# Pairwise-interaction tower on eight cores: fewer tall steps, more flat ones, and a denser lending to GpSimd

## The chip, the cores and the metric

The program runs on all 8 NeuronCores of one Trainium2 chip, each core on 256 of the 2048 rows of the batch, with no exchange between the cores. The metric is the device time of one execution, in microseconds (us), on the slowest core. Lower is better.

## The reference, cut to what matters

Each row of the batch has 32 integer ids, one per table; every id picks a row of 64 numbers. For each of the 496 pairs i < j of the 32 picked vectors there is a 64 x 64 matrix W of its own, and the pair's output is the sum over e of (x_i W)_e (x_j)_e. These 496 numbers and 16 dense ones go through a small network (512 to 512 to 256 to 1).

```python
idx_i, idx_j = np.triu_indices(F, k=1)           # F = 32, D = 64
xi, xj = x[:, idx_i, :], x[:, idx_j, :]
left = jnp.einsum('bpd,pde->bpe', xi, W)
out = jnp.sum(left * xj, axis=-1)                 # 496 numbers a row
h = jnp.concatenate([z, dense_ctx], axis=1)
h = jnp.maximum(h @ W_top1 + b_top1, 0.0)
h = jnp.maximum(h @ W_top2 + b_top2, 0.0)
y = h @ W_top3
```

## The kernel before, in words

**Gather and transposition.** GpSimd (POOL) issues 64 indirect transfers, one for each table and each of the two blocks t of 128 rows (L295 to L300). As they land, TensorE (PE) transposes pairs of fields (L437), and ScalarE (ACT) copies the results to `x` (L323). SyncE (SP) has by then issued the loads of W, of the layer weights and of the dense numbers (L269 to L279). All this is over some 84 us into the profiled execution, and after it comes the stage that the change touches.

**Cells and steps.** The 496 pairs are cut into cells of 16 pairs. There are 24 "row" cells, 4 "square" cells, 2 "next" cells and an "own" cell. The stage is a list of 62 steps (`STEPS`, L77 to L84), and every engine walks this list in order. There are two kinds of step, both with 1024 products a partition.

- A **flat** step does one cell for one block t: rows of the batch on partitions. PE computes `left` = x W into PSUM (`left_flat`, L447 to L465). VectorE (DVE) multiplies it by the other field's values into one of 4 `flat` buffers (`multiply_flat`, L369 to L395). The 16 sums over 64 products are then shared out: ACT takes 8 pairs, each with one activation of 64 elements that accumulates its sum into `z` (`add_up`, L325 to L331); POOL halves the other 8 pairs twice (L306, L309), and DVE ends their sums with a reduction (`end_sums`, L403 to L407), 5 steps later in its own order.
- A **tall** step does half a cell for both blocks: the 128 results of two pairs of fields on partitions, 256 rows of the batch along the free dimension. PE computes `left` (`left_tall`, L467 to L477), DVE multiplies by `x` into one of 8 `tall` buffers (`multiply_tall`, L397 to L401), and PE itself makes the sums, with matmuls against a matrix of ones (`sum_tall`, L479 to L492), two tall steps at a time (a turn) and at least 5 steps late. ACT and POOL do nothing for it, unless it is **lent**: then ACT copies `left` from PSUM to `lent` (`copy_left`, L333 to L339) and POOL does the multiplication (L311 to L317) in place of DVE.

N_TALL = 16 of the row cells are tall. So 32 steps are tall and 30 flat, at even places from 0 to 58, with tall steps between and at the end. `LENT` (L116) lends tall steps 0, 4, ..., 24, seven in all. They stand at steps 1, 9, 17, ..., 49.

**What sets the order.** PE's results go round NLEFT = 3 slots of PSUM, so PE starts step k only when the product (or, for a lent step, ACT's copy) of three steps before has been read out (L515 to L521). DVE starts a flat step only when ACT and DVE have summed the flat step that is four flat steps older (L373 to L375). ACT's order in the loop (L341 to L353) is: the copy of step k+1 if that step is lent, then the 8 sums of step k if it is flat, then, at a few steps, copies of results to `zT`.

```python
for k in range(NSTEP):                       # ScalarE
    if k + 1 in LENT:
        copy_left(k + 1)
    if STEPS[k][0] == "flat":
        add_up(k)
```

**From sums to the network.** The 512 inputs of layer 1 are 4 chunks of 128, two from tall cells and two from flat cells. A chunk of tall sums stands in `sum_ps`, already transposed, and ACT copies it to `zT` (L353, L357); a chunk of flat sums is transposed by PE (`turn_z`, L494 to L504) and copied (L349, L355). After the last step PE does layer 1 for two chunks (L508), turns the last flat chunk (L503), makes the last tall sums (L489), and does layer 1 for the two chunks left, layer 2 (L553) and the output (L557, L559).

Of the kernel before, what the change touches and what calls it, by code (L numbers as in the profile page):

```python
# [13 lines left out]
P = 128  # L14
# [48 lines left out]

N_TALL = 16
CHUNK_CELLS = P // 16
TALL_CELLS = ROW_CELLS[:N_TALL]
FLAT_CELLS = ROW_CELLS[N_TALL:] + OTHER_CELLS + [("own",)]
W_CELLS = FLAT_CELLS[:-1] + TALL_CELLS  # L70
NTALL, NFLAT = 2 * N_TALL, TB * len(FLAT_CELLS)
TALL_CHUNKS = N_TALL // CHUNK_CELLS
FLAT_CHUNKS = NCH - TALL_CHUNKS
NSTEP = NTALL + NFLAT

# [27 lines left out]
NLEFT = 3  # L103
# [9 lines left out]

CAREFUL = 2

LENT = [AT["tall", n] for n in range(0, NTALL - 4, 4)]  # L116
H1_SLOT = (NSTEP - 5) % NLEFT


# [33 lines left out]

SUMS_AT = {AT["tall", NTALL // TALL_CHUNKS * (c + 1) - 1] + SUM_LAG: c for c in range(TALL_CHUNKS - 1)}
Z_FLAT_AT = {AT["flat", CHUNK_CELLS * (c + 1) - 1, TB - 1] + END_LAG + NLEFT + 1: c for c in range(FLAT_CHUNKS - 1)}


def build():  # L160
# [14 lines left out]
    with ExitStack() as ctx:  # L175
# [12 lines left out]
        tall = sb("tall", [P, NTALLS, 2 * BANK])  # L188
        lent = sb("lent", [P, NLENTS, 2 * BANK])
        z = sb("z", [P, TB, FLAT_CHUNKS, P])  # L190
        zT = sb("zT", [P, NCH, TB, P])
        w1 = sb("w1_sb", [P, NCH, H1])
        w2 = sb("w2_sb", [P, K1, H2])
# [22 lines left out]
        ident_zeroed = sem("ident_zeroed")  # L216
        ident_ready = sem("ident_ready")
        picks_ready = sem("picks_ready")
        x_in_psum = sem("x_in_psum")
        x_ready = sem("x_ready")  # L220
        left_done = sem("left_done")
# [35 lines left out]
        def halves(h):  # L257
            return slice(h * D, (h + 1) * D)

        def z_place(k):  # L260

            _, c, t = STEPS[k]
            return t, c // CHUNK_CELLS, 16 * (c % CHUNK_CELLS)

        block = ctx.enter_context(nc.Block())

# [52 lines left out]
        @block.scalar  # L319
        def _(act):  # L320
            for i, (t, m) in enumerate(ARRIVALS):
                act.wait_ge(x_in_psum, i + 1)
                nc.scalar.activation(x[:, m, t, :], x_ps[:, i % K1, :], ACT.Copy).then_inc(x_ready, 1)  # L323

            def add_up(k):  # L325
                t, c, at = z_place(k)
                act.wait_ge(prod_ready, dve_before(k) + 1)
                for r in range(ACT_PAIRS):
                    pair = flat_products(k)[:, r * D:(r + 1) * D]
                    last = nc.scalar.activation(pair, pair, ACT.Copy, accum_out=z[:, t, c, at + r:at + r + 1])  # L330
                last.then_inc(summed_by_act, 1)  # L331

            def copy_left(k):  # L333
                n = lent_before(k)
                act.wait_ge(left_done, k + 1)
                if n >= NLENTS:
                    act.wait_ge(lent_ready, n - NLENTS + 1)
                nc.scalar.activation(lent[:, n % NLENTS, :].rearrange("p (h c) -> p h c", h=2), left_at(k),  # L338
                                     ACT.Copy).then_inc(lent_copied, 1)  # L339

            for k in range(NSTEP):  # L341
# [4 lines that stand above are left out]
                if k in Z_FLAT_AT:  # L346
                    c = Z_FLAT_AT[k]
                    act.wait_ge(z_in_psum, c + 1)
                    nc.scalar.activation(zT[:, TALL_CHUNKS + c, :, :], z_ps, ACT.Copy).then_inc(z_ready, 1)  # L349
                if k in SUMS_AT:  # L350
                    c = SUMS_AT[k]
                    act.wait_ge(tall_summed, NTALL // TALL_CHUNKS * (c + 1) // TURN)
                    nc.scalar.activation(zT[:, c, :, :], sum_ps[:, :, :], ACT.Copy).then_inc(sums_ready, 1)  # L353
            act.wait_ge(z_in_psum, FLAT_CHUNKS)
            nc.scalar.activation(zT[:, NCH - 1, :, :], z_ps, ACT.Copy).then_inc(z_ready, 1)  # L355
            act.wait_ge(tall_summed, NTALL // TURN)
            nc.scalar.activation(zT[:, TALL_CHUNKS - 1, :, :], sum_ps[:, :, :], ACT.Copy).then_inc(sums_ready, 1)  # L357
            act.wait_ge(top_loaded, 16 * N_TOP)
            act.wait_ge(h1_in_psum, 1)
            for q in range(K1 // 2):  # L360
                nc.scalar.activation(h1T[:, q, :], h1_ps[:, q, :], ACT.Relu, bias=b1[:, q:q + 1]).then_inc(h1_by_act, 1)
            act.wait_ge(h2_in_psum, 1)
            nc.scalar.activation(h2T[:, 0, :], h2_ps[:, 0, :], ACT.Relu, bias=b2[:, 0:1]).then_inc(h2_by_act, 1)  # L363
            act.wait_ge(y_in_psum, 1)
            nc.scalar.activation(y_sb[:, :], y_ps, ACT.Copy).then_inc(y_ready, 1)  # L365

        @block.vector
        def _(dve):
            def multiply_flat(k):  # L369
                _, c, t = STEPS[k]  # L370
                s = FLAT_CELLS[c]
                n = flat_before(k)
                if n >= NFLATS:  # L373
                    dve.wait_ge(summed_by_act, n - NFLATS + 1)
                    dve.wait_ge(summed_by_dve, n - NFLATS + 1)  # L375
                fields = rows[:, t, :, :]
                if s[0] == "row":
                    right = fields[:, 2 * s[2]:2 * (s[2] + GROUP), :].rearrange("p f d -> p (f d)")
                    right = right.unsqueeze(1).broadcast_to([P, 2, BANK])
                    factors, out = left_at(k), flat_products(k).rearrange("p (h c) -> p h c", h=2)  # L380
                elif s[0] == "square":
                    right = fields[:, 2 * s[2]:2 * (s[2] + 2), :].rearrange("p f d -> p (f d)")
                    right = right.unsqueeze(1).broadcast_to([P, 4, BANK // 2])
                    factors = left_at(k).rearrange("p h (m c) -> p (h m) c", m=2)
                    out = flat_products(k).rearrange("p (h c) -> p h c", h=4)
                elif s[0] == "next":
                    right = fields.rearrange("p (j f) d -> p j (f d)", f=4)[:, s[1]:s[1] + 4, 2 * D:4 * D]
                    right = right.unsqueeze(1).broadcast_to([P, 2, 4, 2 * D])
                    factors = left_at(k).rearrange("p h (m c) -> p h m c", m=4)
                    out = flat_products(k).rearrange("p (h m c) -> p h m c", h=2, m=4)  # L390
                else:
                    right = fields.rearrange("p (j f) d -> p j (f d)", f=4)[:, :, D:3 * D].rearrange("p j (h d) -> p h j d", h=2)
                    factors = left_at(k).rearrange("p h (j d) -> p h j d", d=D)
                    out = flat_products(k).rearrange("p (h j d) -> p h j d", h=2, d=D)
                nc.vector.tensor_tensor(out, factors, right, ALU.mult).then_inc(prod_ready, 1)  # L395
# [5 lines left out]
                nc.vector.tensor_tensor(tall_products(n), left_at(k), tall_right(n), ALU.mult).then_inc(prod_ready, 1)  # L401

            def end_sums(k):  # L403
                t, c, at = z_place(k)
                dve.wait_ge(quartered, flat_before(k) + 1)
                pairs = flat_products(k).rearrange("p (r d) -> p r d", d=D)[:, ACT_PAIRS:, 0:D // 4]
                nc.vector.tensor_reduce(z[:, t, c, at + ACT_PAIRS:at + 16], pairs, AXIS.X, ALU.add).then_inc(summed_by_dve, 1)  # L407

            for k in range(NSTEP):
                if k not in LENT:  # L410
# [18 lines left out]
        def _(pe):  # L429
# [49 lines left out]
            def sum_tall(n):  # L479
# [1 line left out]
                last_step = AT["tall", n + TURN - 1]  # L481
                pe.wait_ge(prod_ready, dve_before(last_step + 1))
                pe.wait_ge(lent_ready, lent_before(last_step + 1))
                if n and n % (NTALL // TALL_CHUNKS) == 0:
                    pe.wait_ge(sums_ready, n * TALL_CHUNKS // NTALL)
                for i in range(n, n + TURN):
                    s = i % (NTALL // TALL_CHUNKS)
                    for g in range(4):
                        last = nc.tensor.matmul(sum_ps[32 * g:32 * (g + 1), :, :].rearrange("p t n -> p (t n)"),  # L489
                                                picks[:, 30 - 2 * s:62 - 2 * s], tall[:, i % NTALLS, g * ROWS:(g + 1) * ROWS],  # L490
                                                start=s == 0, stop=s == NTALL // TALL_CHUNKS - 1)
                last.then_inc(tall_summed, 1)  # L492

            def turn_z(c):  # L494
                steps = TB * min(CHUNK_CELLS * (c + 1), len(FLAT_CELLS))
                pe.wait_ge(summed_by_act, steps)
                pe.wait_ge(summed_by_dve, steps)
                if c == FLAT_CHUNKS - 1:
# [15 lines left out]
            for k in range(NSTEP):  # L514
# [13 lines left out]
                if given + TURN <= NTALL and AT["tall", given + TURN - 1] <= k - SUM_LAG:  # L528
                    sum_tall(given)
                    given += TURN  # L530
            pe.wait_ge(prod_ready, dve_before(NSTEP - 3))
            pe.wait_ge(top_loaded, 16 * N_TOP)
            for c in range(TALL_CHUNKS - 1):
# [30 lines left out]
def z_order():  # L564

    out = []
    for c in range(TALL_CHUNKS):
        for g in range(4):
            for s in range(NTALL // TALL_CHUNKS):
                m, a = tall_twins(c * NTALL // TALL_CHUNKS + s)  # L570
                out += [(2 * m + g // 2, 2 * (a + g % 2) + i) for i in range(2)]
    for s in FLAT_CELLS:
        out += cell_pairs(s)
    return out

# [33 lines left out]
```

## Time and profile before

| | |
|---|---|
| median of 3 runs | 187.98 us (187.21 to 188.06) |
| the profiled execution, its own time | 187.15 us |
| its span on the slowest core (core 3) | 185.6 us |
| spans of cores 0 to 7 | 182.9, 185.3, 182.7, 185.6, 182.3, 180.1, 182.3, 180.9 us |
| busy in the span: PE, ACT, DVE, POOL | 106.1, 78.4, 70.9, 112.9 us |
| instructions | 3051 |

The span runs from the first to the last instruction on core 3; 1.6 us of the execution's own time lie around it. Busy time of the whole span says little, as the first 84 us are the gather. A duration is that of one instruction from start to end; where instructions of one engine follow each other closely, the step from start to start (the pitch) is shorter than the duration and is what the engine's throughput goes by. A matmul of 32-bit numbers stands as two records in the trace.

### The profile page before, as it was taken

What the parts mean: (1) busy time and instruction counts of PE and PEld (TensorE: products, weight loads), DVE (VectorE), ACT (ScalarE), POOL (GpSimd) and SP (SyncE); (2) the same over time, 40 slices, a digit from 0 to 9 for tenths busy, and PEclk for the clock granted to TensorE, in tenths of its full rate; (3) what the DMA queues carried; (4) which work ended last, traced back from release to release, by engine and by line L of the source; (5) the groups of instructions that cost most, each with busy time, mean ns of one, the idle gap of its engine ahead of it and who ended that gap; (6) DMA issues with size and microseconds to landing.
All of it is one profiled execution on the core that took longest, in us unless ns stands there. A gap on an engine that the chain in (4) does not pass through costs nothing.

```text
span 185.6 us, 3051 instructions; the slowest of 8 cores (180.1 to 185.6 us)
## 1 busy us (share of the span) xinstructions
PE 106.1 (57%) x856; PEld 66.8 (36%) x856; DVE 70.9 (38%) x88; ACT 78.4 (42%) x528; POOL 112.9 (61%) x140
## 2 busy tenths in 40 slices
PE   0001111031111111114646999999999999999995
PEld 0000000010000000001524555555676778887682
DVE  0000000000000000000209898999999798978011
ACT  0022111021111111010009998989898989854111
POOL 4777777777877777840207695959595958622000
PEclk9999999999999999999999999999999999999999
DMA  4999999931111111110000000000000000000000
GB/s 35 265 303 319 332 317 312 321 113 28 28 28 26 23 28 30 28 21 0 0 0 4 0 2 5 0 0 2 4 0 4 2 7 0 5 0 0 4 0 0
DMA packets 5506, 12.04 MB, mean 65 GB/s; under 512 B 2161, under 2 KB 2162, under 8 KB 5362
## 3 DMA queue, kind: packets, MB, share of 16 engines
q1 hardware_dynamic: 3442, 9.76, 16.8%
q0 software_dynamic: 2048, 2.10, 5.8%
q8 instruction: 7, 0.11, 0.2%
q14 instruction: 9, 0.07, 0.1%
HBM read 11.85 MB, written 0.00 MB: 64 GB/s over the span
## 4 chain that ended last, share of the span: by engine, by line
another core or an unknown queue 51%; PE 44%; DVE 2%; issue 1%; ACT 0%; DVEq 0%; ACTq 0%
PE left L475 15%; PE left L462 12%; PE side L489 9%; PE left L508 4%; PE left L455 2%; PE left L553 2%; DVE flat L395 1%; DVE tall L401 1%; PE left L557 0%; PE side L503 0%; ACT h2T L363 0%; PE left L559 0%; ACT y_sb L365 0%; DVEq L411 0%
## 5 line engine op out<-in xcount | busy, mean ns | idle before, releaser
L395 DVE TENSOR_TENSOR flat<-left,rows 128x1024 f32<-128x1024 f32 x30 | 36.5, 1217 | 100.3 <-remote 95.9
L297 POOL DMA_INDIRECT rows<-tbl,ids_sb x64 | 60.6, 946 | 18.6 <-issue 17.0
L330 ACT ACTIVATE flat<-flat 128x64 f32<-128x64 f32 x240 | 57.5, 245 | 5.1 <-DVE flat L395 5.1
L437 PE MATMUL side<-ident,rows 128*128 128x128 f32 x32 | 14.3, 447 | 69.2 <-DMA rows<-tbl,ids_sb 48.5
L330 ACT ACTIVATION_READ_ACCUMULATOR flat<-flat 128x1 f32 x240 | 45.7, 191 | 0.0
L475 PE MATMUL left<-x,w 64*128 64x256 f32 x248 | 34.5, 399 | 7.1 <-DVE flat L395 4.0
L306 POOL TENSOR_TENSOR flat<-flat 128x256 f32<-128x256 f32 x30 | 21.9, 730 | 23.8 <-DVE flat L395 23.7
L323 ACT ACTIVATE x<-side 128x128 f32<-128x128 f32 x32 | 8.9, 277 | 60.8 <-PE side L437 39.5
L437 PEld LDWEIGHTS side<-ident,rows 128*128 128x128 f32 x32 | 5.8, 182 | 77.4 <-issue 77.4
L462 PE MATMUL left<-w,x 64*128 64x512 f32 (+2 forms) x192 | 31.4, 438 | 0.8 <-ACT x L323 0.7
L475 PEld LDWEIGHTS left<-x,w 64*128 64x128 f32 x248 | 23.2, 191 | 20.3 <-issue 18.7
L401 DVE TENSOR_TENSOR tall<-left,x 128x1024 f32<-128x1024 f32 x24 | 29.2, 1218 | 1.2 <-PE left L475 0.7
L316 POOL TENSOR_TENSOR tall<-lent,x 128x1024 f32<-128x1024 f32 x7 | 16.6, 2374 | 7.3 <-ACT lent L338 7.3
L462 PEld LDWEIGHTS left<-w,x 64*128 64x128 f32 x192 | 16.8, 192 | 4.3 <-issue 3.0
L489 PE MATMUL side<-tall,picks 128*32 128x256 f32 x256 | 16.9, 385 | 0.0
L309 POOL TENSOR_TENSOR flat<-flat 128x128 f32<-128x128 f32 x30 | 13.7, 457 | 4.6 <-POOL flat L306 0.5
L338 ACT ACTIVATE lent<-left 128x1024 f32<-128x1024 f32 x7 | 7.2, 1023 | 14.2 <-remote 13.2
L489 PEld LDWEIGHTS side<-tall,picks 128*32 128x32 f32 x256 | 6.8, 109 | 9.6 <-issue 6.4
L407 DVE TENSOR_REDUCE z<-flat 128x8 f32<-128x128 f32 x30 | 8.2, 276 | 0.0
L508 PE MATMUL left<-zT,w_sb 128*128 128x256 f32 x32 | 7.4, 386 | 0.0
L323 ACT ACT_TABLE_LOAD x1 | 1.3, 1283 | 13.0 <-issue 13.0
L508 PEld LDWEIGHTS left<-zT,w_sb 128*128 128x128 f32 x32 | 5.9, 190 | 1.5 <-issue 0.7
(31 smaller groups left out, 26.2 us busy)
## 6 DMA issues: line engine op xcount, KB each, us to landing
w<-w_cross SPq DMA_DIRECT2D x15, 512.0 KB, 6.8
rows<-tbl,ids_sb POOLq DMA_INDIRECT x64
w_sb<-w SPq DMA_DIRECT2D x1, 1024.0 KB
w_sb<-w SPq DMA_DIRECT2D x1, 512.0 KB
w_own_sb<-w_own SPq DMA_DIRECT2D x1, 256.0 KB
ids_sb<-ids SPq DMA_DIRECT2D x1, 32.0 KB, 1.8
z<-dense SPq DMA_DIRECT2D x1, 16.0 KB
w_sb<-w SPq DMA_DIRECT2D x1, 1.0 KB
```

Source lines behind the costliest of these rows:

```text
L297: pool.indirect_dma_start(rows[:, t, f, :], None, tables[f], bass.IndirectOffsetOnAxis(ap=ids[:, t, f:f + 1], axis=0),).then_inc(rows_load ...
L306: nc.gpsimd.tensor_tensor(pairs[:, :, 0:D // 2], pairs[:, :, 0:D // 2], pairs[:, :, D // 2:D], ALU.add).then_inc(halved, 1)
L309: nc.gpsimd.tensor_tensor(pairs[:, :, 0:D // 4], pairs[:, :, 0:D // 4], pairs[:, :, D // 4:D // 2], ALU.add).then_inc(quartered, 1)
L316: nc.gpsimd.tensor_tensor(tall_products(n), lent[:, lent_before(k) % NLENTS, :].rearrange("p (h c) -> p h c", h=2), tall_right(n), ALU.mul ...
L330: last = nc.scalar.activation(pair, pair, ACT.Copy, accum_out=z[:, t, c, at + r:at + r + 1])
L395: nc.vector.tensor_tensor(out, factors, right, ALU.mult).then_inc(prod_ready, 1)
L401: nc.vector.tensor_tensor(tall_products(n), left_at(k), tall_right(n), ALU.mult).then_inc(prod_ready, 1)
L437: nc.tensor.transpose(x_ps[:, i % K1, :], pair, ident[:, :]).then_inc(x_in_psum, 1)
L462: last = nc.tensor.matmul(at[:, h, col:col + 2 * n * D], x[halves(h), m, t, :], w[halves(h), c, col:col + 2 * n * D], start=True, stop=True)
L475: last = nc.tensor.matmul(left_at(k)[:, h, u * ROWS:(u + 1) * ROWS], w[halves(h), i, col:col + P], x[halves(h), m, :, :].rearrange("p t n ...
L489: last = nc.tensor.matmul(sum_ps[32 * g:32 * (g + 1), :, :].rearrange("p t n -> p (t n)"), picks[:, 30 - 2 * s:62 - 2 * s], tall[:, i % NT ...
L508: got = nc.tensor.matmul(h1_ps[:, q, :], w1[:, c, q * P:(q + 1) * P], zT[:, c, :, :].rearrange("p t n -> p (t n)"), start=first and q % 2 ...
```

## The change

N_TALL goes from 16 to 14. So 28 steps are tall and 34 flat, and two row cells that were tall become flat ones. They are the first two in the list of flat cells (flat cells 0 and 1), so steps 0, 1, 3 and 5 are theirs. The flat places are now 0, 1, 3, 5, 7, 8, 10, 12, 14, 15 and so on with period 7, up to 58. Lent are tall steps 0, 3, ..., 21: eight, at steps 2, 9, 16, ..., 51, so every seventh step, each with two flat steps directly ahead of it.

The second chunk of tall sums would have room for 32 pairs more. The 32 sums of the two flat cells go there: ACT and DVE write them to a new tile `z_extra` (128 x 2 x 4 x 32) in place of `z`. It is set to zero once by DVE as its first instruction, and eight matmuls on PE (`turn_extra`, two blocks by four column groups) add it, transposed by the identity, to `sum_ps`, after the turn that sums tall steps 18 and 19. What was written for 16 cells in the indices of chunks is now written with CHUNK_STEPS = 16 tall steps a chunk; the weights of layer 1 are put in the new order on the host.

```diff
-N_TALL = 16
+N_TALL = 14
-TALL_CHUNKS = N_TALL // CHUNK_CELLS
+TALL_CHUNKS = -(-N_TALL // CHUNK_CELLS)
+CHUNK_STEPS = 2 * CHUNK_CELLS
+NEXTRA = TALL_CHUNKS * CHUNK_CELLS - N_TALL
+EXTRA_AT = 32 - 4 * NEXTRA
...
-LENT = [AT["tall", n] for n in range(0, NTALL - 4, 4)]
+LENT = [AT["tall", n] for n in range(0, NTALL - 4, 3)]
...
-SUMS_AT = {AT["tall", NTALL // TALL_CHUNKS * (c + 1) - 1] + SUM_LAG: c for c in range(TALL_CHUNKS - 1)}
-Z_FLAT_AT = {AT["flat", CHUNK_CELLS * (c + 1) - 1, TB - 1] + END_LAG + NLEFT + 1: c for c in range(FLAT_CHUNKS - 1)}
+SUMS_AT = {AT["tall", CHUNK_STEPS * (c + 1) - 1] + SUM_LAG: c for c in range(TALL_CHUNKS - 1)}
+Z_FLAT_AT = {AT["flat", NEXTRA + CHUNK_CELLS * (c + 1) - 1, TB - 1] + END_LAG + NLEFT + 1: c for c in range(FLAT_CHUNKS - 1)}
...
-        def z_place(k):
+        def sums_place(k):
 
             _, c, t = STEPS[k]
-            return t, c // CHUNK_CELLS, 16 * (c % CHUNK_CELLS)
+            if c < NEXTRA:
+                return z_extra[:, t, :, EXTRA_AT + 4 * c:EXTRA_AT + 4 * (c + 1)]
+            c -= NEXTRA
+            at = 16 * (c % CHUNK_CELLS)
+            return z[:, t, c // CHUNK_CELLS, at:at + 16].rearrange("p (a b) -> p a b", b=4)
...
             def add_up(k):
-                t, c, at = z_place(k)
+                if flat_before(k) == 0:
+                    act.wait_ge(extra_zeroed, 1)
...
         @block.vector
         def _(dve):
+            nc.vector.memset(z_extra[:, :, :, :], 0.0).then_inc(extra_zeroed, 1)
...
+            def turn_extra():
+
+                pe.wait_ge(summed_by_act, TB * NEXTRA)
+                pe.wait_ge(summed_by_dve, TB * NEXTRA)
+                for t in range(TB):
+                    for g in range(4):
+                        nc.tensor.matmul(sum_ps[32 * g:32 * (g + 1), t, :], z_extra[:, t, g, :], ident[:, :], start=False, stop=False)
...
                     sum_tall(given)
                     given += TURN
+                    if given == NTALL - CHUNK_STEPS // 2:
+                        turn_extra()
```

## Rows read from the trace of the kernel before

**Rows 1.** The chain that ended last, by line, core 3.
```profile
by line: another core or an unknown queue 51.1%; PE left L475 15.2%; PE left L462 11.9%; PE side L489 8.6%; PE left L508 3.9%; PE left L455 2.0%; PE left L553 1.7%; DVE flat L395 1.3%; issue 0.9%; DVE tall L401 0.7%; PE left L557 0.3%; PE s
```

**Rows 2.** Busy time in eight steps: stretch, length, PE, PEld, DVE, ACT, POOL, granted clock.
```profile
113.70:123.20 9.50, 9.50 (x83) 5.30 (x82) 8.87 (x13) 8.77 (x67) 6.99 (x10) 1.00 0.01 3
```

**Rows 3.** The chain in order of time: start, us, what.
```profile
108.91 1.06 PE left L475 x8
109.98 0.86 PE left L462 x4
...
111.70 1.00 PE left L462 x4
112.70 1.00 PE side L489 x16
```

**Rows 4.** Timeline of ACT: start, us, engine, line, operation, out<-in.
```profile
133.94 1.03 ACT L338 ACTIVATE lent<-left 128x1024 f32<-128x1024 f32 x1 [0.18 <-PE left L475]
134.86 0.25 ACT L330 ACTIVATE flat<-flat 128x64 f32<-128x64 f32 x1
...
140.59 0.36 ACT L353 ACTIVATE zT<-side 128x256 f32<-128x256 f32 x1
```

**Rows 5.** The timeline: ACT's first instruction of the stage and its last waits and sums.
```profile
97.07 1.02 ACT L338 ACTIVATE lent<-left 128x1024 f32<-128x1024 f32 x1 [13.17 <-remote]
...
163.20 0.26 ACT L330 ACTIVATE flat<-flat 128x64 f32<-128x64 f32 x1 [0.44 <-DVE flat L395]
...
166.96 0.26 ACT L330 ACTIVATE flat<-flat 128x64 f32<-128x64 f32 x1 [1.74 <-DVE flat L395]
...
168.79 0.19 ACT L330 ACTIVATION_READ_ACCUMULATOR flat<-flat 128x1 f32 x1
```

**Rows 6.** Who waited for whom from 97 to 186 us: total, times, longest.
```profile
ACT flat L330 <- DVE flat L395: 5.1, 8, 1.7
ACT lent L338 <- PE left L475: 1.0, 5, 0.3
```

**Rows 7.** Timeline of DVE.
```profile
100.54 1.22 DVE L401 TENSOR_TENSOR tall<-left,x 128x1024 f32<-128x1024 f32 x1
101.67 0.28 DVE L407 TENSOR_REDUCE z<-flat 128x8 f32<-128x128 f32 x1
101.87 1.22 DVE L395 TENSOR_TENSOR flat<-left,rows 128x1024 f32<-128x1024 f32 x1
```

**Rows 8.** Timeline of POOL.
```profile
106.96 2.38 POOL L316 TENSOR_TENSOR tall<-lent,x 128x1024 f32<-128x1024 f32 x1
109.29 0.74 POOL L306 TENSOR_TENSOR flat<-flat 128x256 f32<-128x256 f32 x1
110.17 0.46 POOL L309 TENSOR_TENSOR flat<-flat 128x128 f32<-128x128 f32 x1
110.58 0.73 POOL L306 TENSOR_TENSOR flat<-flat 128x256 f32<-128x256 f32 x1
```

**Rows 9.** The start of the stage, from the timeline.
```profile
88.29 1.23 DVE L395 TENSOR_TENSOR flat<-left,rows 128x1024 f32<-128x1024 f32 x1 [88.29 <-remote]
89.76 2.08 PE L475 MATMUL left<-x,w 64*128 64x256 f32 x8 [3.43 <-DVE flat L395]
97.14 1.23 DVE L395 TENSOR_TENSOR flat<-left,rows 128x1024 f32<-128x1024 f32 x1 [7.63 <-remote]
98.24 1.14 PE L475 MATMUL left<-x,w 64*128 64x256 f32 x8 [3.16 <-ACT lent L338]
```

**Rows 10.** The same copy on core 0 and core 6, from their timelines.
```profile
94.12 1.02 ACT L338 ACTIVATE lent<-left 128x1024 f32<-128x1024 f32 x1 [7.29 <-PE left L475]
...
92.36 1.02 ACT L338 ACTIVATE lent<-left 128x1024 f32<-128x1024 f32 x1 [6.20 <-PE left L475]
```

**Rows 11.** The chain in order of time, after the last step.
```profile
169.27 3.65 PE left L508 x16
172.92 0.22 PE side L503 x2
```

More of the change, by code:

```diff
@@ L190, in build @@
         z = sb("z", [P, TB, FLAT_CHUNKS, P])
+        z_extra = sb("z_extra", [P, TB, 4, 32])
         zT = sb("zT", [P, NCH, TB, P])
@@ L218, in build @@
         picks_ready = sem("picks_ready")
+        extra_zeroed = sem("extra_zeroed")
         x_in_psum = sem("x_in_psum")
@@ L329, in add_up @@
                     pair = flat_products(k)[:, r * D:(r + 1) * D]
-                    last = nc.scalar.activation(pair, pair, ACT.Copy, accum_out=z[:, t, c, at + r:at + r + 1])
+                    last = nc.scalar.activation(pair, pair, ACT.Copy, accum_out=sums_place(k)[:, r // 4, r % 4:r % 4 + 1])
                 last.then_inc(summed_by_act, 1)
@@ L351, in _ @@
                     c = SUMS_AT[k]
-                    act.wait_ge(tall_summed, NTALL // TALL_CHUNKS * (c + 1) // TURN)
+                    act.wait_ge(tall_summed, CHUNK_STEPS * (c + 1) // TURN)
                     nc.scalar.activation(zT[:, c, :, :], sum_ps[:, :, :], ACT.Copy).then_inc(sums_ready, 1)
@@ L403, in end_sums @@
             def end_sums(k):
-                t, c, at = z_place(k)
+                if flat_before(k) == 0:
+                    dve.wait_ge(extra_zeroed, 1)
                 dve.wait_ge(quartered, flat_before(k) + 1)
-                pairs = flat_products(k).rearrange("p (r d) -> p r d", d=D)[:, ACT_PAIRS:, 0:D // 4]
-                nc.vector.tensor_reduce(z[:, t, c, at + ACT_PAIRS:at + 16], pairs, AXIS.X, ALU.add).then_inc(summed_by_dve, 1)
+                pairs = flat_products(k).rearrange("p (a b d) -> p a b d", b=4, d=D)[:, ACT_PAIRS // 4:, :, 0:D // 4]
+                nc.vector.tensor_reduce(sums_place(k)[:, ACT_PAIRS // 4:, :], pairs, AXIS.X, ALU.add).then_inc(summed_by_dve, 1)
             for k in range(NSTEP):
@@ L483, in sum_tall @@
                 pe.wait_ge(lent_ready, lent_before(last_step + 1))
-                if n and n % (NTALL // TALL_CHUNKS) == 0:
-                    pe.wait_ge(sums_ready, n * TALL_CHUNKS // NTALL)
+                if n and n % CHUNK_STEPS == 0:
+                    pe.wait_ge(sums_ready, n // CHUNK_STEPS)
                 for i in range(n, n + TURN):
-                    s = i % (NTALL // TALL_CHUNKS)
+                    s = i % CHUNK_STEPS
                     for g in range(4):
@@ L490, in sum_tall @@
                                                 picks[:, 30 - 2 * s:62 - 2 * s], tall[:, i % NTALLS, g * ROWS:(g + 1) * ROWS],
-                                                start=s == 0, stop=s == NTALL // TALL_CHUNKS - 1)
+                                                start=s == 0, stop=i + 1 in (CHUNK_STEPS, NTALL))
                 last.then_inc(tall_summed, 1)
+            def turn_extra():
[4 more added lines that the diff above has]
+                        nc.tensor.matmul(sum_ps[32 * g:32 * (g + 1), t, :], z_extra[:, t, g, :], ident[:, :], start=False, stop=False)
             def turn_z(c):
-                steps = TB * min(CHUNK_CELLS * (c + 1), len(FLAT_CELLS))
+                steps = TB * min(NEXTRA + CHUNK_CELLS * (c + 1), len(FLAT_CELLS))
                 pe.wait_ge(summed_by_act, steps)
@@ L568, in z_order @@
         for g in range(4):
-            for s in range(NTALL // TALL_CHUNKS):
-                m, a = tall_twins(c * NTALL // TALL_CHUNKS + s)
+            for n in range(c * CHUNK_STEPS, min((c + 1) * CHUNK_STEPS, NTALL)):
+                m, a = tall_twins(n)
                 out += [(2 * m + g // 2, 2 * (a + g % 2) + i) for i in range(2)]
-    for s in FLAT_CELLS:
+            if c == TALL_CHUNKS - 1:
+                for s in FLAT_CELLS[:NEXTRA]:
+                    out += cell_pairs(s)[4 * g:4 * (g + 1)]
+    for s in FLAT_CELLS[NEXTRA:]:
         out += cell_pairs(s)
```

## The prediction

> **What bounds the kernel now.** I read the chain of waits first, then busy time by stretch, then the timelines of the engines. The chain's first half is the gather, which the change leaves alone; nearly all the rest is PE: the left matmuls, the sums of the tall steps, layer 1 [rows 1]. In a stretch of eight steps (four flat, four tall, one of them lent) PE is busy for the whole 9.50 us, DVE for 8.87, ACT for 8.77, POOL for 6.99 [rows 2]. So PE sets the pace, at 9.50 / 8 = 1.19 us a step, but ACT and DVE stand right behind it. What the reader is to see: an edit that moves work from PE to ACT has under 1 us in eight steps to spend.
>
> **Prices, per engine.**
> - PE: a left step repeats every 0.86 us; the step before a turn of sums takes up to 1.00, the turn 1.00, the step behind it 1.06 [rows 3]. From the whole stretch: 9.50 - 8 x 0.86 = 2.62 for two turns, so 1.31 us a turn with its edges.
> - ACT: between two copies stand 24 sums, from 134.86 to 140.59, so 0.239 us each, and a flat step costs 8 x 0.239 = 1.91. A lent copy takes 134.86 - 133.94 = 0.92 to the next start; a zT copy 0.36 [rows 4].
> - DVE: 1.13 us a multiplication, 0.20 a reduction, from start to start [rows 7].
> - POOL: 2.33 for a lent multiplication, 0.88 + 0.41 = 1.29 for the two halvings of a flat step [rows 8].
>
> **The change, part by part.**
>
> *Four steps turn from tall to flat.* PE loses two turns: 2 x 1.31 = 2.62 us less; a flat row step costs it the same 0.86 as a tall one. ACT gains 4 x 1.91 = 7.65 us, POOL 4 x 1.29 = 5.2 us, DVE four reductions, 0.8 us. The number of steps stays at 62. No DMA moves: the same bytes of W come in a new order, long before the stage.
>
> *Lending every third tall step.* Eight instead of seven: one multiplication less for DVE (1.13 us), one more for POOL (2.33) and one more copy for ACT (0.92).
>
> *The pace that follows.* The pattern now has seven steps: four flat, three tall, one lent. PE: 7 x 0.86 + 1.5 x 1.31 = 7.99. DVE: 6 x 1.13 + 4 x 0.20 = 7.58. POOL: 4 x 1.29 + 2.33 = 7.49. ACT: 4 x 1.91 + 0.92 = 8.56, the longest. That is 1.22 us a step by ACT where PE had 1.19. ACT becomes the bound, and the pace is a little slower.
>
> *Can ACT's backlog hide?* PE at the old kind of pace would gain 8.56 - 7.99 = 0.57 us on ACT in each of seven patterns, some 4 us. It can't be that far ahead. Each lent step has two flat steps directly ahead of it, and ACT's order puts the copy behind the sums of the first of them and ahead of those of the second. PE's step three later needs that copy to have emptied the slot. Step 12 of PE, say, waits for the copy of step 9, which stands behind the sums of step 7: product, 1.91 of sums, 0.92 of copy fill the time that PE needs for the steps between, so a backlog of ACT stops PE within about one step. Behind PE's wait stand all later left steps, and DVE and POOL wait for those. The four flat buffers are a second, looser tie.
>
> *The ledger of ACT.* Before, ACT works from 97.07 to 168.79 + 0.19 = 168.98, that is 71.9 us [rows 5]. Its work by pitch: 30 x 1.91 + 7 x 0.92 + 2 x 0.36 = 64.5. So 7.4 us are idle or lost in restarts; 6.1 of them stand among the waits, on DVE and PE [rows 6]. After: 34 x 1.91 + 8 x 0.92 + 0.72 = 73.1, which is 8.6 more. Of this, 1.9 go ahead of 97.07: with the first lent step at 2 instead of 1, no copy stands ahead of the sums of step 0, whose product is there at 88.29 + 1.23 [rows 9]. That leaves 71.2. Idle time that stays: about 0.5 us at the start (ACT's copy would end at 97.99, the product of step 1 comes at about 97.14 + 1.23 + 0.1), and 2.8 at the end, where the own cell makes PE and DVE late as before: 0.44 and 1.74 [rows 5], with 0.6 for a smaller wait ahead of them. So ACT ends at 97.07 + 71.2 + 3.3 = 171.6, **2.6 us later**.
>
> *From there to the end* nothing is removed: PE does two chunks of layer 1 in 3.65 us and then turns the last flat chunk [rows 11], and two turns of tall sums are left over as before. PE runs in step with ACT up to the last steps, so this tail moves by the same 2.6 us.
>
> *turn_extra.* Eight matmuls with 32-column weights, two records each, so 16 records of half the columns of a turn of sums. By the nearest row a turn's 16 records take 1.00 [rows 3]; half the columns bounds it below at 0.5. I take 1.00 as the shape of the weights is the same. In the forecast it lies in PE's slack of 0.57 a pattern and mostly costs nothing; without that cover, 1.0 us. The Trainium skill, TensorE: Matmul & The Clock Gate, section Measured speedup vs the span model, lets four column tiles run at once for one matmul's time plus about 4 ns a tile; by that these four packs would be some 0.26 us, an estimate from its figures. But by that a turn would take about 0.48, and the trace has 1.00, so the measurement decides; the forecast is the same by either.
>
> *The rest at nothing.* DVE's memset lies at the start, where DVE is idle for 88 us [rows 9]; if it came later it would cost well under one multiplication. The waits on extra_zeroed and those of turn_extra (sums of steps 0 to 5, wanted at step 51) were met long before. turn_z(0) and both zT copies of mid-stage now come at step 42; PE's turn for tall step 16 waits for the copy at step 46, with left step 47 behind it. Four steps of distance are kept, so I put 0 to 0.5 us on it, inside PE's slack.
>
> **Sum.** +2.6 us. The profiled execution took 187.15 and would become 189.75. It stands 0.8 below the median of the runs shown, and what I forecast is a median: 187.98 + 2.6 = 190.6. Bounds of ACT's idle time: with all 7.4 us kept, +6.7; with none, ACT would end 0.7 earlier than before and PE would decide, which is the first rival.
>
> **Rivals.**
> - *PE stays the bound, and the kernel is faster.* If ACT's backlog does hide in the buffers up to the last step, only PE's work counts: -2.62 + 1.00 = -1.6, so 186.4. Place: the slot of a lent step; it decides if ACT's copies come no later than PE wants them. For it: ACT's 71.2 us of work do fit into the old 71.9. Against: ACT would have to be busy without one gap, while two thirds of its idle time at the start and the end come from products that aren't there. Chance 0.12.
> - *The start moves.* On core 3 ACT's first copy and DVE's second product come at 97.07 and 97.14, on a wait that no recorded work ends [rows 9]; the same copy is at 94.12 on core 0 and 92.36 on core 6 [rows 10]. With another order of first steps this delay may go. Then the slowest are cores like core 0, with 182.9 + 2.6 = 185.5 of span against 185.6: no change, 187.9. For it: cores 0 and 6 show that it isn't in the program. Against: two of eight cores have it, and the first steps still run over the same semaphores. Chance 0.10; as much the other way is in the range.
> - *PE slows in its new gaps.* PE would idle about 0.5 us in each pattern. At the start eight records took 2.08 us, and 1.14 at 98.24 [rows 9]. If four left steps ran at the slow figure, that is 4 x 0.94 - 0.57 = +3.2 beyond the forecast: 193.8. Against: those 1.14 came right after 3.16 us of idle PE, longer than any gap that I expect, and the granted clock in the stage is 1.00, the 2.4 GHz level [rows 2]. Chance 0.03. The Trainium skill, TensorE: Matmul & The Clock Gate, section What's actually happening, says that the throttled state is the default and activity lifts it, which speaks against any change that gives PE gaps; the 1.14 after idle time speaks against it here.
> - *POOL falls behind.* Its 7.49 of 8.56 leave 1.07, but a lent multiplication stands ahead of the halvings of two flat steps. Were it the bound with 0.5 us of waits a pattern beyond ACT's, seven patterns give +3.5 more: 194.1. Chance 0.05.
>
> **How the numbers follow.** The forecast has 0.70. Its own range is 188.6 to 192.4: below by what of the 3.3 us of idle time might go and of the start, above by idle time that stays in mid-stage (half of the 4 us between 3.3 and 7.4). For 8 in 10 I reach down to 187.7, which takes in the case of a moved start, and leave out the first rival below and the slow PE and POOL above. About 0.5%, 0.94 us, is what a measurement of this kernel can tell from no change. Faster by more: 0.12, the first rival. Within: 0.10 for the start and 0.05 for a forecast that comes out under +0.94. Slower: 0.73.
>
> **What would show it.** In the profile after: ACT busy without gaps from about 100 to 160, its waits on DVE and PE far below 6.1 us; PE with waits of its own in mid-stage, on ACT's lent copy or on products; a pattern of seven steps in about 8.56 us (DVE or ACT from one lent copy to the next); the last sum at about 171.6 if the stage starts as here. Wrong if copies follow each other in about 8.0 us with PE fully busy, or if ACT shows waits of over 5 us in the stage.

## The result and the profile after

The changed kernel takes 190.38 us (median of 5; 187.41 before, median of 5): 1.0152 times as long, interval 1.0122 to 1.0183, so +2.9 us. The forecast was 190.6, in the range of 187.7 to 192.4, on the side that had 0.73.

First the spans of the cores (those of before stand in the table above):

```profile
core 1: 182.6 us, clock 1.000
core 3: 183.5 us, clock 1.000
...
core 5: 188.1 us, clock 1.000
...
core 7: 188.5 us, clock 1.000
```

The slowest core is now core 7; before it was core 3. The even cores went from between 182.3 and 182.9 to between 185.2 and 186.1, about 3 us each, and the slow pair is now cores 5 and 7 instead of 1 and 3, with the same late start. The timeline at the start of the stage on core 7:

```profile
97.17 1.23 DVE L408 TENSOR_TENSOR flat<-left,rows 128x1024 f32<-128x1024 f32 x1 [6.83 <-PE left L489]
97.31 1.02 ACT L349 ACTIVATE lent<-left 128x1024 f32<-128x1024 f32 x1 [4.85 <-PE left L489]
```

That is the time at which core 3 began before [rows 5, 9], so the two traces can be laid beside each other. The busy time between lent copies, two patterns of seven steps (stretch, length, PE, PEld, DVE, ACT, POOL, granted clock):

```profile
124.08:132.68 8.60, 8.31 (x63) 4.59 (x62) 8.04 (x11) 8.60 (x68) 6.98 (x10) 1.00 0.00 1
132.68:141.29 8.61, 8.42 (x82) 5.25 (x81) 7.37 (x10) 8.61 (x66) 6.98 (x10) 1.00 0.01 3
```

ScalarE is busy for the whole of both, and a pattern takes 8.60 us where the sum of ScalarE's pitches was 8.56. Not every pattern does: from the first copy on the seven take 9.15, 8.60, 9.02, 8.60, 8.61, 9.13 and 8.55 us. TensorE has gaps, which it did not have in the eight steps of before [rows 2]. Who waited for whom from 92 us on:

```profile
DVE flat L408 <- ACT flat L341: 4.2, 6, 1.0
DVE flat L408 <- PE left L476: 3.2, 5, 1.4
...
ACT flat L341 <- DVE flat L408: 2.9, 5, 1.7
...
PE left L476 <- ACT lent L349: 0.9, 3, 0.3
```

ScalarE waits on products for 2.9 us instead of 5.1, and no longer on TensorE behind the first copy [rows 6]. New are VectorE's waits on ScalarE's sums, by way of the four flat buffers, and short waits of TensorE on lent copies. The end of the stage, from ScalarE's timeline (the last flat step's sums) and from the chain in order of time:

```profile
169.85 0.26 ACT L341 ACTIVATE flat<-flat 128x64 f32<-128x64 f32 x1 [1.74 <-DVE flat L408]
```

```profile
157.89 0.44 PE side L514 x16
...
172.16 3.65 PE left L530 x16
175.82 0.22 PE side L525 x2
```

The last sums begin at 169.85 and take 1.9 us, to some 171.8 (forecast: 171.6, from 168.98 [rows 5]). The last flat chunk is turned at 175.82 instead of 172.92 [rows 11]: 2.9 us, all of the difference of the spans. L514 is turn_extra, 0.44 us.

So the profile reads much as forecast, down to ScalarE nearly without a gap (59.43 us busy of the 60 from 100 to 160). But the chain that ended last runs over ScalarE only in mid-stage:

```profile
122.15 0.63 ACT flat L341 x5
...
141.38 0.92 ACT lent L349
142.30 0.14 issue
142.44 1.13 PE left L476 x8
```

For these 20 us it stands on ScalarE's sums and copies; ahead of them and behind them it goes between TensorE and VectorE. Whether ScalarE's load is the cause is another matter, and the experiments say that it mostly is not. Three of the runs below came on a chip whose cores 0 to 3 were disturbed in nearly every run; for these I give the span of the slowest of cores 4 to 7 (median over the runs), which for the kernel before was 185.9 us there, and for the changed kernel on its own chip 188.4.

### The profile page after: what moved, and what is told of

Same layout as the page of the kernel before. It is cut to its first block, busy times and chain, and to the rows that moved or that the text cites. A ratio compares the mean times of both kernels' runs of the same rounds, so it can differ in the third digit from the quotient of the medians.

```text
span 188.5 us, 3087 instructions; the slowest of 8 cores (182.6 to 188.5 us)
## 1 busy us (share of the span) xinstructions
PE 107.0 (57%) x824; PEld 65.3 (35%) x824; DVE 70.9 (38%) x92; ACT 86.4 (46%) x593; POOL 119.8 (64%) x149
## 4 chain that ended last, share of the span: by engine, by line
another core or an unknown queue 46%; PE 30%; ACT 11%; DVE 7%; issue 4%; DVEq 0%; ACTq 0%
PE left L489 10%; ACT flat L341 9%; PE left L476 6%; PE side L503 5%; PE left L530 4%; DVE flat L408 3%; DVE tall L414 2%; PE left L469 2%; PE left L577 2%; ACT lent L349 1%; DVE z L421 1%; PE side L476 1%; PE left L581 0%; PE side L525 0%
## 5 line engine op out<-in xcount | busy, mean ns | idle before, releaser
L408 DVE TENSOR_TENSOR flat<-left,rows 128x1024 f32<-128x1024 f32 x33 | 39.8, 1219 | 102.4 <-remote 87.7
L341 ACT ACTIVATE flat<-flat 128x64 f32<-128x64 f32 x272 | 65.2, 246 | 9.3 <-DVE flat L408 9.3
L341 ACT ACTIVATION_READ_ACCUMULATOR flat<-flat 128x1 f32 x272 | 52.2, 192 | 0.0
L476 PE MATMUL left<-w,x 64*128 64x512 f32 (+2 forms) x204 | 36.0, 465 | 8.5 <-DVE flat L408 6.5
L316 POOL TENSOR_TENSOR flat<-flat 128x256 f32<-128x256 f32 x34 | 24.7, 727 | 23.7 <-DVE flat L408 23.7
L489 PE MATMUL left<-x,w 64*128 64x256 f32 x224 | 30.8, 393 | 1.1 <-DVE tall L414 0.7
L414 DVE TENSOR_TENSOR tall<-left,x 128x1024 f32<-128x1024 f32 x20 | 24.3, 1216 | 0.9 <-PE left L489 0.7
L326 POOL TENSOR_TENSOR tall<-lent,x 128x1024 f32<-128x1024 f32 x8 | 18.9, 2364 | 3.1 <-ACT lent L349 2.9
L319 POOL TENSOR_TENSOR flat<-flat 128x128 f32<-128x128 f32 x34 | 15.6, 458 | 4.9
L503 PE MATMUL side<-tall,picks 128*32 128x256 f32 x224 | 14.8, 384 | 0.0
```

Of the source, the lines that this page charges most:

```text
L316: nc.gpsimd.tensor_tensor(pairs[:, :, 0:D // 2], pairs[:, :, 0:D // 2], pairs[:, :, D // 2:D], ALU.add).then_inc(halved, 1)
L319: nc.gpsimd.tensor_tensor(pairs[:, :, 0:D // 4], pairs[:, :, 0:D // 4], pairs[:, :, D // 4:D // 2], ALU.add).then_inc(quartered, 1)
L326: nc.gpsimd.tensor_tensor(tall_products(n), lent[:, lent_before(k) % NLENTS, :].rearrange("p (h c) -> p h c", h=2), tall_right(n), ALU.mul ...
L476: last = nc.tensor.matmul(at[:, h, col:col + 2 * n * D], x[halves(h), m, t, :], w[halves(h), c, col:col + 2 * n * D], start=True, stop=True)
L489: last = nc.tensor.matmul(left_at(k)[:, h, u * ROWS:(u + 1) * ROWS], w[halves(h), i, col:col + P], x[halves(h), m, :, :].rearrange("p t n ...
```

## The experiments

**Relieve ScalarE.** In the changed kernel, two of its eight sums are left out; zeros stand in their place, written at the very start.

```diff
-                for r in range(ACT_PAIRS):
+                for r in range(ACT_PAIRS - 2):
...
+            nc.vector.memset(z[:, :, 0:FLAT_CHUNKS - 1, :], 0.0).then_inc(extra_zeroed, 1)
+            nc.vector.memset(z[:, :, FLAT_CHUNKS - 1, 0:P - ND], 0.0).then_inc(extra_zeroed, 1)
```

> The changed kernel, but ScalarE sums six instead of eight pairs of each flat step; the other two sums are left out (zeros stand in their place). ScalarE's work in the stage falls by 34 x 2 x 0.239 = 16.3 us, to 6.7 us in seven steps. Theory (ScalarE's work sets the pace of 8.60 us in seven steps): TensorE with 7.99 becomes the bound, lent copies follow each other in about 8.0 us, and the time falls to 185 to 186.5 us, below the kernel before. Rival (the round of TensorE's three slots and VectorE's products takes about 8.6 us in seven steps by itself, and ScalarE only happens to need as much): copies stay 8.5 to 8.6 us apart and the time stays within 0.8 us of the changed kernel's 190.4.

Measured: 189.93 us, 1.0102 of the kernel before (1.007 to 1.0134), where the changed kernel has 1.0152. Sixteen us of ScalarE's work are gone and some 0.5 to 0.9 us came back. Waits from 106 to 160 us, and two copies in ScalarE's timeline:

```profile
ACT flat L341 <- DVE flat L410: 10.9, 13, 1.1
...
DVE flat L410 <- PE left L478: 5.7, 8, 1.5
```

```profile
124.71 1.00 ACT L349 ACTIVATE lent<-left 128x1024 f32<-128x1024 f32 x1
...
133.31 1.00 ACT L349 ACTIVATE lent<-left 128x1024 f32<-128x1024 f32 x1
```

ScalarE now idles, 10.9 us in this stretch, and the copies are still 8.60 us apart. The rival holds: something else takes 8.6 us in seven steps too. TensorE's turns of sums give the whole stage. Twelve of them stand among the steps, and in the changed kernel the first and the last begin 65.66 us apart:

```profile
104.33 1.07 PE L503 MATMUL side<-tall,picks 128*32 128x256 f32 x16
...
169.99 1.07 PE L503 MATMUL side<-tall,picks 128*32 128x256 f32 x16
```

Here it is 65.19 us (104.03 to 169.22 on core 3, granted clock 1.00), 0.47 less, and 0.40 of this lies between the second turn and the third (5.23 us in the changed kernel, 4.83 here). The chain in order of time shows what takes 8.6 us:

```profile
116.98 1.00 PE side L505 x16
117.98 1.06 PE left L478 x4
119.04 0.89 PE left L491 x8
...
120.43 0.28 DVE z L423
120.71 1.14 DVE tall L416
...
121.99 1.13 PE left L491 x8
```

While TensorE makes a turn of sums it delivers no left products, and VectorE, which was spared a lent step shortly before, waits (0.56 us ahead of 119.29 in its timeline). Then VectorE has a product, a reduction and a tall product in a row. TensorE fills its three slots meanwhile, with steps that begin at 118.87, 119.73 and 120.66 in its timeline; the next one wants the slot that the tall product reads, and begins at 121.99, 1.33 us after the one before, where left steps repeat every 0.86. Neither is busy all the time (7.99 and 7.58 of 8.60 by their pitches), but the chain passes from one to the other.

**More flat buffers.** NFLATS = 6 instead of 4 in the changed kernel.

> The changed kernel with six flat buffers instead of four. The prediction had the lent step's slot as the tie that stops TensorE when ScalarE is late, and the flat buffers as the looser one: then nothing changes, within 0.5 us of 190.4. Rival (VectorE's waits on ScalarE, 4.2 us in six waits in the profile after, are the tie): those waits vanish, TensorE runs up to two flat steps further ahead of ScalarE and does layer 1 earlier, and 0.7 to 2.5 us are gained, 188 to 189.7.

Measured: 190.11 us, 1.0115 (1.0052 to 1.0178). Against 1.0152 that is no difference beyond the intervals. VectorE's waits on ScalarE fell only to 3.1 us, and most copies stay 8.6 us apart. One pattern is shorter: the third copy is followed by the fourth after 8.61 us (115.09, 123.70) instead of 9.02. First and last turn are 65.25 us apart (104.29 to 169.54 on core 3), 0.41 less than in the changed kernel, and all of it lies between the second turn and the third, where the relief of ScalarE had saved its 0.40. So the four flat buffers were a tie, the one through which ScalarE's lateness reached TensorE, but in one place only, and worth 0.4 us.

**Undo the lending, or do it alone.** In the changed kernel each fourth tall step is lent again, and in the kernel before each third.

```diff
-LENT = [AT["tall", n] for n in range(0, NTALL - 4, 3)]
+LENT = [AT["tall", n] for n in range(0, NTALL - 4, 4)]
```

> The changed kernel with each fourth tall step lent, as before the change: six copies instead of eight, so ScalarE has 1.8 us and GpSimd 4.7 us less to do, VectorE 2.3 us more. Theory (ScalarE's total work decides): 1.2 to 1.8 us faster than the changed kernel, 188.6 to 189.2. Rival (the round of slots decides, or VectorE): 189.7 or more.

Measured: 189.91 us, 1.0104 (1.0024 to 1.0185). Some 0.5 us less than the changed kernel by the medians, too little for the theory of ScalarE's total.

> The kernel before with each third tall step lent: ten copies instead of seven, nothing else. ScalarE gets 2.8 us more, inside the 7.4 us that it had idle, GpSimd 7 us more, VectorE 3.4 us less; TensorE's work is the same. Theory (TensorE sets the pace of before): within 1.0 us of 187.4. Rival (the lending itself costs, by the slot that waits for a copy): +1.0 to +2.5 us, so that part of the change alone explains a good part of the loss.

Measured: 189.22 us, 1.0094 (1.0049 to 1.0138), so +1.7 us. Cores 4 to 7 had a granted clock of 0.96 to 0.99 there; on cores 0 to 3, with 0.99 to 1.00, the slowest went from 185.7 to 187.05 us of span (medians), +1.35. The lending alone, with ScalarE's added 2.8 us well inside its idle time and less work for VectorE, costs about half of what the whole change costs. By the medians the two parts do not add up: four tall steps fewer, with the old lending, +2.3; the new lending alone, +1.7; both, +2.9.

**Same work, other places.** If places rather than work decide, moving lent steps must move the time. First in the changed kernel, the same number of lent steps as in the run just above.

```diff
-LENT = [AT["tall", n] for n in range(0, NTALL - 4, 3)]
+LENT = [4, 13, 20, 34, 48, 51]
```

> The changed kernel with six lent steps as in the run that lent each fourth tall step, but at steps 4, 13, 20, 34, 48 and 51 instead of 2, 11, 20, 30, 39 and 48. Every engine has the same work as in that run; only the places differ, chosen by laying the steps out with the pitches of the rows so that TensorE's turns of sums and VectorE's free step fall together less badly. Theory (TensorE and VectorE stop each other through the three slots, at places set by the order of turns, reductions and lent steps): 0.7 to 1.3 us faster than that run's 189.9, so 188.4 to 189.2. Rival (some engine's sum of work sets the time): the same 189.9 within 0.4 us.

Measured: 189.24 us, 1.0089 (1.0056 to 1.0122), 0.7 us less than 189.91, but the intervals overlap. In the traces of core 3 the first and the last turn are 64.56 us apart (104.54 to 169.10) against 65.09 (104.03 to 169.12), 0.53 less: the places count here, by about that much. Then in the kernel before:

```diff
-LENT = [AT["tall", n] for n in range(0, NTALL - 4, 4)]
+LENT = [1, 3, 17, 19, 33, 35, 49]
```

> The kernel before with its seven lent steps at 1, 3, 17, 19, 33, 35 and 49 instead of 1, 9, 17, 25, 33, 41 and 49: the same work for every engine, two lent steps close together and then none for long. Theory (places decide, by the three slots): 1.2 to 2.4 us slower than the kernel before's 187.5, and TensorE, which was busy without a gap, shows waits on VectorE's products. Rival (TensorE's work alone sets the time of before): within 0.5 us of it.

Measured: 190.94 us, 1.0178 (1.0134 to 1.0222): +3.4 us, with not one instruction more. The place of lent steps alone is worth as much as the whole change. But the wait was not the one named. From the chain in order of time:

```profile
120.28 0.73 POOL flat L306
...
121.55 2.38 POOL tall L316
123.93 0.14 issue
124.07 1.07 PE side L489 x16
```

TensorE's turn of sums stands in its order with a wait for the lent product, and two lent steps close together make GpSimd late for it. Two turns wait so, 1.2 us in all, and a third waits 0.41 for ScalarE's copy to `zT`; that is about half of the 2.9 us by which this profile's span is longer (188.5 against 185.6). So there are several ties of this kind, and which one bites depends on the order.

**Another order of the changed kernel's steps.** The 62 steps, the cells and their sums stay; the order and the lent steps differ.

```diff
-    places = [n * (NSTEP - 4) // (NFLAT - 1) for n in range(NFLAT)]
-    return [flat.pop(0) if k in places else tall.pop(0) for k in range(NSTEP)]
+    kinds = "FFFTFTTFTFFFTTFTFTFFTFTFTFTFTFTFTFTTFFFTTFFTFTFFTFTFFTFFTFTTFT"
+    return [flat.pop(0) if kind == "F" else tall.pop(0) for kind in kinds]
...
-LENT = [AT["tall", n] for n in range(0, NTALL - 4, 3)]
+LENT = [5, 15, 24, 28, 32, 50]
```

> The changed kernel (14 tall cells, the sums of two flat cells in the last tall chunk) with the 62 steps in another order, and six lent steps at 5, 15, 24, 28, 32 and 50, both chosen by laying the steps out with the rows' pitches. Theory (the places ate what two turns fewer should have given TensorE): 1.2 to 2.0 us faster than the kernel before, 185.5 to 186.5, and TensorE nearly without gaps. Rival (34 flat steps cost more than they save in any order, by ScalarE's 65 us of sums): no better than 188.5.

Measured: 187.64 us, 1.0019 (0.9988 to 1.005). As fast as the kernel before, with 34 flat steps and ScalarE's 65 us of sums. Six lent steps in regular places gave 1.0104 and six in other places 1.0089; with the steps too in another order it is 1.0019, for the same work of every engine. The last two ran on one chip, 189.24 and 187.64 us, and their intervals lie apart. The rival is out; the gain of 1.2 us and more did not come either. TensorE is busy in the chain nearly without a break from 103 us on, but at the start it lost time:

```profile
100.86 0.80 ACT flat L341 x6
101.67 0.01 issue
101.67 0.57 ACT flat L341 x4
102.25 0.91 ACT lent L349
103.16 0.14 issue
103.29 1.14 PE left L489 x8
```

The first lent copy, step 5, stands behind the sums of three flat steps (0, 1 and 2), and TensorE waits for its slot. A second order, "FFTFTFFTFTFTFTFFTFTFTFTFFTFTFTFTFTFTFFTTTFFTFFTFTFTFFTTFFFTTFT" with lent steps 2, 11, 20, 29, 33 and 50, was to mend that.

> The changed kernel with a second order of the same 62 steps and six lent steps at 2, 11, 20, 29, 33 and 50. The first reordered kernel lost about 2 us at the start, where ScalarE's first lent copy stood behind four flat steps; this one begins like the changed kernel (flat, flat, tall and lent), and is otherwise laid out with the rows' pitches. Theory (order and places set the time; the two turns fewer are worth something once TensorE is not stopped): 1.0 to 2.0 us faster than the kernel before, 185.5 to 186.5, the last flat chunk turned at about 171.7 instead of 172.9. Rival (the first order only made up for the loss by chance, nothing is to be had): 187.5 or more.

Measured on the chip mentioned above: 185.95 us of span on the slowest of cores 4 to 7 against 185.9 for the kernel before, so no difference.

> The second reordered kernel once more, unchanged, to have it beside the run without two of the sums and beside the kernel before on one chip. By its undisturbed cores so far it is as fast as the kernel before, within 0.4 us: so -0.7 to +0.5 us against it. If the order were worth what TensorE's two turns cost, it would be 1.0 us or more faster.

Measured on another chip: 187.57 us against 187.58, 0.9994 (0.9973 to 1.0015). It is no better than the kernel before. The theory that the saved turns come back once the order is right missed by its 1.0 us.

> The second reordered kernel with six of ScalarE's eight sums (two left out, zeros in their place). In the trace of the second order TensorE stood still once in mid-stage behind a backlog of ScalarE's sums, at 142.7 to 149.6 us. Theory (order decides first, and ScalarE's load is the next limit once the order is better): that stop goes, and the time falls below the kernel before, by 0.8 to 1.8 us, while the same relief was worth only about 0.5 us in the changed kernel's own order. Rival (ScalarE's load is of no account in this order either): within 0.4 us of the second reordered kernel on the same chip.

Measured on the same chip: 186.95 us, 0.9964 (0.9946 to 0.9981). ScalarE's relief is worth 0.6 us here, where the theory had 0.8 at least and the rival 0.4 at most, and about as much as in the changed kernel's own order. The stop in mid-stage was to go. From the chain of core 5, first with all sums (the repeated run), then with six:

```profile
141.56 1.04 PE side L503 x16
...
145.29 1.28 ACT flat L341 x10
146.56 0.08 issue
146.65 1.18 ACT flat L341 x10
147.83 0.01 issue
147.84 1.18 ACT flat L341 x10
...
150.85 1.13 PE left L489 x8
151.98 1.00 PE side L503 x16
```

```profile
141.26 1.04 PE side L505 x16
...
144.81 0.28 DVE z L423
...
147.46 1.17 DVE flat L410
...
149.17 1.24 DVE flat L410
150.41 0.14 issue
150.54 1.14 PE left L491 x8
151.68 1.00 PE side L505 x16
```

TensorE goes on at 150.54 instead of 150.85, but it was 0.30 us ahead before the stop as well (141.26 instead of 141.56). From the turn ahead of the stop to the turn behind it, it takes 10.42 us with all sums and with six: the stop did not get shorter. Where ScalarE's sums were the last to finish, VectorE's products and reductions now are, at the same time. What the relief gave came between the second turn and the third, 4.82 us instead of 5.23. That is the pattern of the reliefs of ScalarE: behind its work stands another engine's, of nearly the same length.

**Relieve VectorE, alone and with ScalarE.** In the changed kernel the reductions add 2 instead of 16 terms (the rest are left out); in one of two runs ScalarE also has six sums.

```diff
-                pairs = flat_products(k).rearrange("p (a b d) -> p a b d", b=4, d=D)[:, ACT_PAIRS // 4:, :, 0:D // 4]
+                pairs = flat_products(k).rearrange("p (a b d) -> p a b d", b=4, d=D)[:, ACT_PAIRS // 4:, :, 0:2]
```

> The changed kernel with the shorter reductions on VectorE alone, ScalarE with all its eight sums. If ScalarE and the round of TensorE and VectorE are two limits of about the same height (8.56 and some 8.6 us in seven steps), relief of one alone shows little: 0 to 0.7 us faster than the changed kernel, 189.6 to 190.4. If the round alone were the limit, the gain would be like that of both reliefs together, 1.2 us or more.

> The changed kernel with six of ScalarE's eight sums (two left out, zeros in their place), and VectorE's reductions adding 2 instead of 16 terms a pair (the other terms left out), which about halves them. Theory (with ScalarE out of the way the round of TensorE and VectorE is the bound, so relief of VectorE shows): 1.2 to 1.9 us faster than the changed kernel's 190.3, so 188.4 to 189.1. Rival (neither counts, TensorE's work alone): within 0.6 us of the run with six sums alone, 189.7.

Measured, both on the chip mentioned above, cores 4 to 7: 188.1 us of span with the shorter reductions, 187.4 with both reliefs (185.9 for the kernel before there; 188.4 for the changed kernel on its own chip). Some 0.3 and 1.0 us less than the changed kernel. The order is as expected, but the two chips differ, and the spans carry the start of the stage too. The turns, on cores with a granted clock of 1.00, are clearer. First and last turn are 64.92 us apart with the shorter reductions (101.10 to 166.02 on core 4) and 64.38 with both reliefs (101.77 to 166.15 on core 4), against 65.66. So within the stage VectorE's relief is worth 0.74 us, ScalarE's 0.47 and both together 1.28, the 1.2 that was expected for both, though VectorE's alone is slightly above the 0.7 expected of it. A reduction takes 0.16 instead of 0.28 us now, and seven of the eleven intervals between turns are 0.11 to 0.12 us shorter: VectorE's reduction stands in TensorE's way there.

## Why the prediction came out as it did

- *The number and the sign* came out: +2.9 us where +2.6 was forecast, with a pattern of 8.60 us in mid-stage (8.56; three of the seven took 9.02 to 9.15), the last sums ending near 171.8 (171.6) and the tail moving with them.
- *The step that failed is "ACT becomes the bound".* The ledger compared each engine's sum of work in seven steps and took the longest, ScalarE's 8.56. But TensorE and VectorE together also take 8.6, although neither's own work does: through three slots they can be ahead of each other by little, and in the new order turns, lent steps and reductions come at places where now one waits and now the other. Taking 16 us off ScalarE left the copies 8.60 us apart and gave 0.5 to 0.9 us of 2.9, while shorter reductions, 0.12 us each, took 0.74 us off the stage. The price of ScalarE's work in the ledger was right (its 73.1 adds up to 73.0); it was not what the end waited for alone. That it agreed within 0.3 us is luck, a coincidence of two limits of the same height.
- *"Can ACT's backlog hide?"* named the lent step's slot as the tie and the flat buffers as the looser one. It was the other way round: six flat buffers took 0.41 us off the stage, nearly all of the 0.47 that ScalarE's relief did. Both are small against 2.9, so neither tie was the one that counts.
- *"PE loses two turns: 2 x 1.31 = 2.62 us less"* is TensorE's price alone, and no order tried gave it back. At best the changed cells reached the time of the kernel before, and 0.6 us less with work left out.
- *turn_extra* was taken as 1.00 and bounded below at 0.5; it took 0.44, outside the bounds. It was put in slack, so the forecast did not hang on it; in the profile it stands in the chain that ended last, so it may have cost its 0.44, which no run tests.
- *The first rival* (TensorE stays the bound, 186.4) was refuted in this order of steps. *The moved start*: the late pair of cores stands on the other die and started as late as before, so it neither gave nor took. *Slow TensorE and late GpSimd*: the granted clock stayed 1.00 and no wait on GpSimd stands among the longer ones. GpSimd's lateness did show in the run with lent steps in pairs.
- *The test that I gave for the forecast* (ScalarE without gaps, 8.56 a pattern) was nearly met by a kernel in which ScalarE is a small part of the cause. It couldn't tell two limits of one height apart; only the run with less of ScalarE's work could.

What stays open: how much of the 2.9 us belongs to which handover. Shown is that places alone, at the same work, make up 1.6 us on one chip (189.24 to 187.64 with six lent steps) and 3.4 us in the kernel before; not shown is an order that gives the saved turns back.

## What to carry to other kernels

An engine that is busy without a gap need not be the bound: take work off it and see whether the period moves. Where engines pass few buffers round, the sum of each engine's work is only a lower bound of the period; the order in which long and short pieces meet decides, and a schedule that alternates evenly (flat, tall, flat, tall, one turn each four steps) can be worth as much as the 2.6 us of work saved here. Before changing the split of work, try the same split in another order, as that costs little to build.

## What the runs showed of the hardware

- The late start of one pair of odd cores goes with the chip, not with the kernel: the kernel before had it on cores 1 and 3 in the profile above (185.3 and 185.6 us against 182.7 and 182.9 of their even neighbours), and on another chip it had it on cores 5 and 7 (185.6 and 185.4 against 182.5 and 182.8 in one run). Of the four chips of the experiments, two had it on cores 1 and 3 and two on 5 and 7, with every kernel that ran there. What makes these cores late stays open.
- Sixteen records of matmuls with 32-column weights and 128 columns took 0.44 us in the chain (turn_extra), those with 256 columns 1.00 us (a turn); in the timeline they last 0.62 and 1.07 us from the first start to the last end. So half the columns cost about half the time, with weights of the same shape.
